# Two moves in a transformer kernel: the expert rows are added to the residual by accumulating transfers from GpSimd's queue, and the attention output is copied one exponential earlier

## The edit

Both runs of the first layer's FFN are changed, as they share the function. GpSimd, once its scatters have landed, issues eight transfers that read `Yt` and add into `X`; SyncE's reads into `Hx` and VectorE's eight adds of 128x512 are gone, and VectorE takes the statistics of a chunk as soon as that chunk has landed. In the attention, ScalarE copies the output of the pair before between the third and the fourth exponential of step 1, where it did so behind the fourth.

```diff
@@ stage_ffn_switched @@
-    X, G = K["X"], F["Hx"][:, :, 0:D]
+    X = K["X"]
...
@@ block.sync @@
-            sp.wait_ge(s_all, 1)
-            for c in range(CHUNKS):
-                sp.dma_start(G[:, c * CT:(c + 1) * CT, :], Yt[:, c * CT:(c + 1) * CT, :]).then_inc(s_ga[c], 16)
-            for c in range(CHUNKS):
-                sp.wait_ge(s_ga[c], 16)
@@ block.gpsimd @@
             nc.gpsimd.tensor_tensor(out=tick[:, :], in0=K["zero"][:, :], in1=K["zero"][:, :], op=ALU.add
                                     ).then_inc(s_all, 1)
+            pool.wait_ge(s_all, 1)
+            for c in range(CHUNKS):
+                nc.gpsimd.dma_start(X[:, c * CT:(c + 1) * CT, :], Yt[:, c * CT:(c + 1) * CT, :], accum_op=ALU.add
+                                    ).then_inc(s_ga[c], 16)
+            for c in range(CHUNKS):
+                pool.wait_ge(s_ga[c], 16)
@@ block.vector @@
             for c in range(CHUNKS):
                 dve.wait_ge(s_ga[c], 16)
-                xc = X[:, c * CT:(c + 1) * CT, :]
-                nc.vector.tensor_tensor(out=xc, in0=G[:, c * CT:(c + 1) * CT, :], in1=xc, op=ALU.add).then_inc(s_x, 1)
-                if c:
-                    dve.wait_ge(s_x, c)
-                    stats.dve(nc, (c - 1) * CT, CT)
-            dve.wait_ge(s_x, CHUNKS)
-            stats.dve(nc, TILES - CT, CT)
+                stats.dve(nc, c * CT, CT)
@@ stage_attention, block.scalar @@
                         nc.scalar.activation(pT[:, (PT_ * i + s) % 3 * 4 + n, :], ps_p[:, k % SLOTS, :], ACT.Exp,
                                              scale=SCALE).then_inc(s_e, 1)
-                    if s == 1 and i:
-                        evac_out(i - 1)
+                        if s == 1 and n == 2 and i:
+                            evac_out(i - 1)
```

More of the change, by code:

```diff
@@ L722, in stage_ffn_switched @@
         s_ga = [m.sem(f"s_ga{c}") for c in range(CHUNKS)]
-        s_x = m.sem("s_x")
         tick = m.sb("tick", [P, 1])
```

## The program it belongs to

```python
# x: (4, 1024, 128) float32
x = x + 0.5 * _L0_ffn_ref(_layernorm(x), ...)      # "fa": 7 experts of width 352, top 1, and one shared
x = x + _L0_attn_ref(_layernorm(x), ...)           # 16 heads of width 8, 1024 keys
x = x + 0.5 * _L0_ffn_ref(_layernorm(x), ...)      # "fb": the same FFN again
x = x + 0.5 * _L1_ffn_ref(_layernorm(x), ...)
x = x + _L1_attn_ref(_layernorm(x), ...)
x = x + 0.5 * _L1_ffn_ref(_layernorm(x), ...)

def _L0_ffn_ref(x, ...):
    probs = jax.nn.sigmoid(logits)
    topk_probs, topk_idx = jax.lax.top_k(probs, 1)
    switched = jnp.zeros_like(xf)
    for e in range(n_experts):
        y = _swiglu(xf, ew1[e], ew2[e], ew3[e])
        switched = switched + jnp.where(sel == e, p, 0.0)[:, None] * y
    return 0.5 / total_weight * shared_out + switched / total_weight

def _L0_attn_ref(x, ...):
    scores = jnp.einsum('bhnd,bhmd->bhnm', q, k) * scale
    attn = jax.nn.softmax(scores, axis=-1)
    out = jnp.einsum('bhnm,bhmd->bhnd', attn, v)
    return out.transpose(0, 2, 1, 3).reshape(B, N, D) @ Wo.T
```

## The kernel as it stood

| | before |
|---|---|
| median of 3 runs | 1700.6 us (1699.95 to 1702.44) |
| the profiled execution, its own time | 1699.78 us |
| its span in the profile | 1698.0 us |
| mean granted TensorE clock | 0.89 |
| busy: TensorE / VectorE / ScalarE / GpSimd | 79% / 66% / 48% / 15% |
| row maxima on VectorE in the attention, 512 | 606.1 us busy, 43.9 us idle before them |
| exponentials on ScalarE in the attention, 1024 | 536.0 us busy, 101.4 us idle before them |
| copies of the pair output, 32 | from 362.7 to 985.7 us of the span |
| statistics behind the adds, stage "fa" | from 226.3 to 238.7 us of the span |
| statistics behind the adds, stage "fb" | from 1277.2 to 1289.5 us of the span |

### Its profile

How to read it: one execution, slowest core, us unless ns; L and a number is a source line. 1 busy time by engine, 2 the same in 40 slices (tenths; PEclk the granted TensorE clock), 3 DMA queues, 4 the chain that set the end, 5 groups by cost and what they waited for, 6 DMA issues and landing times. The chain is left out here.

```text
span 1698.0 us, 25775 instructions
## 1 busy us (share of the span) xinstructions
PE 1340.8 (79%) x8426; PEld 648.7 (38%) x8427; DVE 1116.0 (66%) x2069; ACT 820.7 (48%) x1724; POOL 257.7 (15%) x444
## 2 busy tenths in 40 slices
PE   5989926799999999999999868898974577557665
PEld 5556613111122222222212137576653363334535
DVE  5534467899999999999999544543436646223763
ACT  2222215278888888888888813232215122212512
POOL 0524414121012102200000000601440000000000
PEclk9999969599999999999999985899995788758778
DMA  7111121111211111112121008200111000000001
GB/s 221 36 29 46 47 74 22 12 21 25 26 25 24 25 23 24 23 25 26 25 27 16 6 2 251 84 9 26 47 41 51 10 5 7 0 0 3 1 10 51
DMA packets 53981, 60.51 MB, mean 36 GB/s; under 512 B 14512, under 2 KB 42384, under 8 KB 52592
## 3 DMA queue, kind: packets, MB, share of 16 engines
q1 hardware_dynamic: 49520, 50.12, 14.5%
q0 software_dynamic: 4352, 8.99, 1.6%
HBM read 32.00 MB, written 16.40 MB: 29 GB/s over the span
## 5 line engine op out<-in xcount | busy, mean ns | idle before, releaser
L1294 DVE TENSOR_REDUCE at_negm<-at_ps_s 128x1 f32<-128x1024 f32 x512 | 606.1, 1221 | 43.9 <-PE at_ps_s L1338 37.3
L1323 ACT ACTIVATE at_pT<-at_ps_p 128x512 f32<-128x512 f32 x1024 | 536.0, 603 | 101.4 <-PE at_ps_p L1351 101.3
L1338 PE MATMUL at_ps_s<-a_KT,a_QT 48*128 48x512 bf16 x1024 | 344.4, 396 | 5.6 <-DVE at_negm L1294 3.0
L1351 PE MATMUL at_ps_p<-a_QT,a_KT 50*128 50x512 bf16 x1024 | 315.5, 385 | 35.2 <-ACT at_pT L1323 29.4
L1372 PE MATMUL at_ps_o<-at_pT,a_vx 128*9 128x512 f32 x2048 | 269.4, 598 | 21.0 <-ACT at_oT L1311 21.0
L1351 PEld LDWEIGHTS at_ps_p<-a_QT,a_KT 50*128 50x128 bf16 x1024 | 76.2, 94 | 359.3 <-ACT at_pT L1323 332.1
L1338 PEld LDWEIGHTS at_ps_s<-a_KT,a_QT 48*128 48x128 bf16 x1024 | 75.3, 94 | 92.5 <-DVE at_negm L1294 70.3
L1263 POOL TENSOR_TENSOR at_mp<-at_negm,g_zero 128x16 bf16<-128x16 f32 x32 | 6.9, 215 | 598.1 <-DVE at_negm L1294 443.2
L2276 DVE RECIPROCAL sc_sq<-sc_sq 128x128 f32<-128x128 f32 (+11 forms) x27 | 20.3, 751 | 74.3 <-ACT sc_sq L2246 74.3
L1372 PEld LDWEIGHTS at_ps_o<-at_pT,a_vx 128*9 128x9 f32 x2048 | 31.5, 88 | 81.9 <-issue 43.0
L841 DVE TENSOR_TENSOR fax_gu<-fax_ps_b,fax_sg 128x352 f32<-128x352 f32 x36 | 18.9, 525 | 59.2 <-ACT fax_sg L817 59.2
(11 more groups left out here) (450 smaller groups left out, 2245.3 us busy)
## 6 DMA issues: line engine op xcount, KB each, us to landing
g_xwgu<-xwgu SPq DMA_DIRECT2D x4, 1536.0 KB, 27.6
Hs<-fill SPq DMA_DIRECT2D x2, 2600.0 KB, 10.9
a_QT<-a_parts SPq DMA_DIRECT2D x64, 48.0 KB
a_KT<-a_parts SPq DMA_DIRECT2D x64, 48.0 KB
g_xwd<-xwd SPq DMA_DIRECT2D x4, 768.0 KB, 32.1
g_w<-w SPq DMA_DIRECT2D x2, 1232.0 KB, 15.1
fax_hs<-Hs SPq DMA_DIRECT2D x18, 130.0 KB
fbx_hs<-Hs SPq DMA_DIRECT2D x18, 130.0 KB, 2.1
```

Of the source, the lines that this page charges most:

```text
L1294: nc.vector.tensor_reduce(out=negm[:, u, at:at + 1], in_=ps_s[:, h, :], axis=AX.X, op=ALU.max, negate=True).then_inc(s_mx, 1)
L1323: nc.scalar.activation(pT[:, (PT_ * i + s) % 3 * 4 + n, :], ps_p[:, k % SLOTS, :], ACT.Exp, scale=SCALE).then_inc(s_e, 1)
L1338: mm = nc.tensor.matmul(ps_s[:, h, half * CW:(half + 1) * CW], QT[r, i % RING, t * P:(t + 1) * P], KT[r, i % RING, half * CW:(half + 1) * ...
L1351: nc.tensor.matmul(ps_p[:, k % SLOTS, :], KT[r, i % RING, s * P:(s + 1) * P], QT[r, i % RING, half * CW:(half + 1) * CW], start=True, stop ...
```

## A guess before measuring

The prediction took no attention engine as full and the loop of TensorE and ScalarE, through the wait for the copy, as the path. From 1700.6 us it took 14.9 off and added 2 for the FFN ends: 1688 us, range 1681 to 1700.

## Measured

Run time went down by 0.52%.

| | before | after |
|---|---|---|
| median | 1700.6 us (1699.95 to 1702.44, 5 runs) | 1691.71 us (1690.39 to 1695.14, 5 runs) |
| ratio, 95% interval | | 0.9948 [0.9934, 0.9963] |
| span of the profile | 1698.0 us | 1689.9 us |
| mean granted TensorE clock | 0.890 | 0.887 |
| first to last copy of a pair's output | 622.9 us | 608.4 us |

The kernel is 8.9 us faster, by the medians. The change pulls both ways: in the profile the copy gave about 15 us, and the FFN ends took back 2.6 and 2.2 us.

A forecast was written before the change was run, and what follows sets the result against it.

The forecast's parts named there:

- The copy lies on the path: Attention, 31 pair boundaries: TensorE waits 0.68 us for ScalarE's output copy; one exponential earlier saves 0.48 us each, 14.9 us.
- Nothing is given back: Attention, pair boundary: the exponential that is now later feeds a slot TensorE needs only after the value products.
- no engine was full: Attention: no engine is full; at pair boundaries TensorE waits 0.68 us and VectorE misses its scores for 0.77 us.
- The eight adds are saved, and slower transfers eat the saving: FFN ends: adds of at most 5.5 us a run go; GpSimd's transfers make the 17.4 us chain 15 to 23, likeliest 18.
- About 1 us lost a run: FFN ends: the chain with accumulating transfers loses about 1 us a run, 2 us in both.
- The way to a slower kernel: FFN ends: accumulating transfers of about 4 us each add some 34 us, giving about 1720 us; chance of slower 0.08.

## Afterwards

### Why the prediction was right, and where one term missed

The main cause of the measured 8.9 us is the copy of a pair's output, which ScalarE now makes one exponential earlier: TensorE's wait for it fell from 21.0 to 5.8 us. ("Value products" below are TensorE's products of the exponentials with the values; a pair of heads sums them up in one bank, which ScalarE copies out.) With that move alone the kernel took 1686.3 us against 1702.1, a ratio of 0.9906 [0.9875, 0.9937]; with the accumulating transfers alone it took 1708.3 us, a ratio of 1.004 [1.0024, 1.0056].

**The copy lies on the path: right, in mechanism and in size.** The prediction read that TensorE can't start the next pair's first value products before ScalarE has copied the old pair out, and that one place in ScalarE's order is worth 0.48 us at each of 31 boundaries, 14.9 us in all. Measured: a pair takes 19.74 us instead of 20.22, and the copies from first to last, 30 full pairs and a shorter last one, take 608.4 us instead of 622.9. The first copy comes 0.4 us sooner behind the start of the stage, but it comes as soon with the copy in its old place and only the transfers changed, so that is no evidence. With the copy one exponential later than before, a pair takes 20.72 us: over these three places, each place in ScalarE's order costs 0.48 to 0.50 us a pair.

**Nothing is given back: right.** The displaced exponential feeds a slot that TensorE needs only after the value products. TensorE's wait for the copy fell by 15.2 us, VectorE's idle time ahead of the row maxima by 14.3 and ScalarE's ahead of the exponentials from 101.4 to 86.4. TensorE's own waits for exponentials ahead of the scores are 28.7 us, and were 29.4. That no engine was full, as the prediction said, holds only just: VectorE is busy for 18.9 us of a pair that took 20.22 us and takes 19.74.

**The eight adds are saved, and slower transfers eat the saving: right in mechanism, a little off in size.** The prediction took up to 5.5 us of adds against a slower chain, from the first issue to the last statistics, and put it at 18 us instead of 17.4. It measured 17.2, so the chain itself lost nothing. VectorE starts on the first chunk 4.7 us after the first issue instead of 2.8, and it waits again ahead of several later chunks, up to 1.04 us; the adds that it no longer makes pay for that. Most of the slowness comes with the adding: with plain transfers from the same GpSimd queue and VectorE's adds put back, the first chunk was there after 3.3 us, the median from issue to landing of 256 KB was 4.5 us instead of 8.1, and an issue cost GpSimd 0.76 us instead of 1.33. The Trainium skill, page "DMA: Bandwidth & Descriptors", section "SWDGE vs HWDGE vs iDMA", says that accumulating belongs to the DMAs that GpSimd issues; no run here tries it from another engine. The Trainium skill, the same page, section "Anatomy of one DMA — SWDGE (gpsimd) path", fits about 2.0 us plus the bytes over 436 GB/s, an estimate of 2.6 us for 256 KB. Even the first of the eight transfers here takes longer, 3.3 us plain and 4.7 us adding, until VectorE starts on it, and the measurements decide.

**About 1 us lost a run: the step that missed.** The two ends of the FFN lost 2.6 and 2.2 us. The prediction rounded 0.6 us a run (18 against 17.4) up to 1 and took 2 us for both; it summed the chain up to the last statistics and stopped there, and put nothing for how the stage is left. All engines leave a stage together, and GpSimd ends its part with a drain. Before, GpSimd had no more work from 222 us on, so that its drain could go on behind VectorE's work. Now GpSimd waits for the last transfer and drains after it, and the other engines wait: VectorE's gap between its last statistics and the next stage grew from 1.18 to 3.72 us, and from 1.64 to 3.86 in the second run of the FFN. With GpSimd leaving as soon as it had issued, the gap was 1.66 and 1.80 us and the kernel took 1687.9 us; with the drain left out and GpSimd still waiting, the gap was 1.24 and 1.36 us, which shows that it was the drain. This term, 4.8 us in all instead of 2, is 2.8 of the 3.7 us between the 1688 us forecast and the 1691.7 measured. What the rest is made of is not shown: code that the change doesn't touch differed by 2.7 us between the two profiles, ahead of the first of these ends, and that is more than what is left.

**The way to a slower kernel, transfers of 4 us each, didn't come.** VectorE starts on the first chunk 4.7 us and on the last 15.9 us after the first issue, so a transfer costs 1.6 us in the stream.

### What to carry to other kernels

Where every turn of a loop waits for one operation, moving it up by one place in its engine's order is worth one operation's spacing per turn, here 0.48 us a pair, until an engine of the loop is full: read the spacing from the timeline, check what the displaced operation feeds, and compare the busiest engine's time with the turn. Before handing the last work of a stage to another engine, look at what that engine still does on leaving the stage: an engine that was idle hid it. Adding in flight saves the adder's time only if the slower transfers keep up with what follows them. Here they did, and the exposed drain still made the second move a loss, at a ratio of 1.004 with the transfers alone.

### What was not expected of the hardware

- GpSimd's drain at the end of a block, exposed, cost 2.5 us of gap at both places (3.72 us against 1.24 without the drain in the first run of the FFN, 3.86 against 1.36 in the second).
- An accumulating read of 256 KB from DRAM into SBUF, one of eight issued in a row, took 8.1 us at the median from issue to landing where the plain one from the same queue took 4.5, with issues 1.33 us apart against 0.76.
- The last pair of the attention, in which TensorE has no scores by query left to make, took 16.2 to 16.3 us at a granted clock of 1.00 in six of the eight kernels' profiles, and 23.7 and 24.0 us at 0.57 in two (with the copy one exponential later, and with the drain left out), 7.4 and 7.7 us more. What TensorE did before doesn't tell them apart: in the 20 us before, it was busy for 16.8 and 17.2 us in the two, and for 16.7 and 17.2 us in the kernels before and after, at a clock of 1.00 in all four. In the kernel before the clock fell too, but only behind the last copy: it was 0.50 from 989 to 1001 us of the span. Why it fell earlier in some executions stays open; in one execution it can hide the difference of a few us that a change is meant to make.
